# A two-layer graph network on one core: loops written out, node work in four parts, placing products moved

**Trace summary.** How to read it: one execution, slowest core, us unless ns; L and a number is a source line. 1 busy time by engine, 2 the same in 40 slices (tenths; PEclk the granted TensorE clock), 3 DMA queues, 4 the chain that set the end, 5 groups by cost and what they waited for, 6 DMA issues and landing times. The chain is left out here.

```text
span 3622.0 us, 80596 instructions
## 1 busy us (share of the span) xinstructions
PE 2361.1 (65%) x28686; PEld 1969.6 (54%) x28686; DVE 2691.1 (74%) x7882; ACT 818.5 (23%) x2133; POOL 2326.7 (64%) x2318
## 2 busy tenths in 40 slices
PE   4246665555556666555566666568888888888885
PEld 3134444434344444434444545368878887888884
DVE  5347776666667777666777774788988988889996
ACT  1001111101011111110111111234444444444442
POOL 1777777777777777777777750046656665666664
PEclk9867666666667676666666775589999999999998
DMA  3356555555556555555655550034434444444432
GB/s 71 91 142 153 131 129 128 129 128 129 129 136 151 137 129 129 129 128 128 154 141 129 131 133 1 0 116 142 141 130 143 141 142 131 141 141 143 142 135 86
DMA packets 174896, 451.90 MB, mean 125 GB/s; under 512 B 78204, under 2 KB 86172, under 8 KB 156460
## 3 DMA queue, kind: packets, MB, share of 16 engines
q1 hardware_dynamic: 116552, 393.72, 37.5%
q0 software_dynamic: 51712, 53.25, 7.4%
q10 hardware_dynamic: 6372, 1.41, 0.2%
HBM read 383.50 MB, written 64.73 MB: 124 GB/s over the span
## 5 line engine op out<-in xcount | busy, mean ns | idle before, releaser
L406 POOL DMA_INDIRECT gathered<-a_table,block_ids x1612 | 1586.0, 984 | 560.0 <-issue 491.3
L1064 POOL TENSOR_TENSOR messages<-messages 128x476 f32<-128x476 f32 x343 | 336.7, 982 | 564.8 <-DVE messages L1109 564.8
L597 DVE TENSOR_TENSOR messages<-messages 128x256 f32<-128x256 f32 (+1 forms) x441 | 184.3, 418 | 499.6 <-ACT messages L446 487.1
L445 ACT ACTIVATE messages<-before_relu 128x256 f32<-128x256 f32 (+1 forms) x441 | 167.6, 380 | 1529.0 <-PE before_relu L505 1526.9
L505 PE MATMUL before_relu<-rows_of_a,identity_f 128*128 128x256 f32 (+1 forms) x882 | 322.9, 454 | 258.8 <-DMA rows_of_a<-a_rows_by_edge 258.8
L988 PE MATMUL kv_up<-qkv_parts,gathers 128*128 128x128 bf16 x7203 | 461.5, 220 | 0.0
L1067 POOL TENSOR_TENSOR messages<-messages 128x476 f32<-128x476 f32 x343 | 398.9, 1163 | 62.1 <-POOL messages L1064 62.1
L988 PEld LDWEIGHTS kv_up<-qkv_parts,gathers 128*128 128x128 bf16 x7203 | 410.7, 98 | 0.0
L1025 ACT COPY scatter<-scatter_turned 128x896 bf16<-128x896 bf16 x343 | 310.9, 907 | 365.0 <-PE scatter_turned L975 365.0
L1084 DVE TENSOR_SCALAR gathers<-id_rows_spread,iota_part_from 128x1792 bf16<-128x1792 bf16 x343 | 384.8, 1122 | 4.6 <-DMA id_rows_spread<-id_rows 4.6
L997 PE MATMUL sums<-messages,scatter 128*128 128x204 bf16 x2401 | 278.1, 254 | 166.3 <-POOL messages L1067 166.3
(11 more groups left out here) (176 smaller groups left out, 3610.2 us busy)
## 6 DMA issues: line engine op xcount, KB each, us to landing
id_rows_spread<-id_rows SPq DMA_DIRECT2D x343, 448.0 KB, 3.6
edges_turned<-edge SPq DMA_DIRECT2D x196, 560.0 KB
rows_of_a<-a_rows_by_edge SPq DMA_DIRECT2D x49, 1120.0 KB
a_rows_by_edge<-gathered SPq DMA_DIRECT2D x44, 1120.0 KB, 4.3
gathered<-a_table,block_ids POOLq DMA_INDIRECT x1612
qkv_table<-qkv_parts SPq DMA_DIRECT2D x50, 144.0 KB, 3.5
a_rows_by_edge<-gathered SPq DMA_DIRECT2D x4, 576.0 KB, 2.8
a_table<-a_rows SPq DMA_DIRECT2D x13, 128.0 KB, 2.0
```

The lines of the kernel that those rows point to most:

```text
L406: pool.indirect_dma_start(GB[s][:, k * F:k * F + F], None, atable, bass.IndirectOffsetOnAxis(block_ids[s][:, k:k + 1], 0)).then_inc(s_gb[s ...
L1064: pool.tensor_tensor(m[:, :, 1, :], m[:, :, 0, :], top[:, :, 0, :], ALU.subtract).then_inc(s_r1, 1)
```

**Starting point.**

| what | value |
|---|---|
| median of the runs | 3619.58 us |
| profiled execution, time / span | 3623.79 / 3622.0 us |
| busy PE / VectorE / ScalarE / GpSimd | 65% / 74% / 23% / 64% |
| mean granted TensorE clock | 0.786 |
| first gather of layer 0 / start of the last | 70.95 / 2147.2 us |
| last row of layer 0 kept | 2205.92 us |
| first transpose of `nodes` / first of layer 1 | 2223.68 / 2378.4 us |
| last row of layer 1 kept | 3588.36 us |
| first output store issued | 3612.11 us |

**Computes.**

```python
h = relu(layernorm(x))
z = concat(h[src], edge_attr)                       # layer 0
m = relu(z @ W1 + b1) @ W2 + b2
n = segment_sum(m, dst) / max(degree, 1) + h
x = x + gamma * layernorm(n) + beta
h = relu(layernorm(x))
q, k, v = h[src] @ Wq, h[dst] @ Wk, h[dst] @ Wv     # layer 1, 4 heads of 16
e = exp(clip(sum_d(q * k), -10, 10))
x = x + segment_sum(e / (segment_sum(e, src)[src] + 1e-8) * v, src)
```

**Patch.**

`PARTS` cuts the 49 tiles into 12, 12, 12 and 13. `prepare` loads x and normalizes it by part, counts the sampled ids first, and loads the ids of the first two gather blocks. In `layer0` PE, ScalarE and VectorE have all 49 windows written out (SyncE was so already, and GpSimd's gathers keep their loop); a window's 35 placing products leave the gaps between its groups and stand ahead of the third chunk of ranks of the next window, with two buffers for `OH`, `OHv` and `RK`. `nodes` runs by part, with the projections of one part between the norms of the next; the f32 copy of q, k and v moves from VectorE to ScalarE. In `layer1` four engines have the turns written out (SyncE keeps its loops). `finish` divides and stores by part.

```diff
+PARTS = [(0, 12), (12, 24), (24, 36), (36, NT)]
-PAIR = 12 * PER
+PAIR = 2 * PER
...  prepare, SyncE, VectorE, PE
+            for c, (a, e) in enumerate(PARTS):
+                whole = min(e, NT - 1)
+                sp.dma_start(t["x"][:, a:whole, :], x[a * P:whole * P, :].rearrange("(t p) f -> p t f", p=P)).then_inc(s_x[c], 16)
+                if c == 0:
+                    sp.dma_start(si[:, :], sampled).then_inc(s_s, 16)
...
+            for m in range(2):
+                sp.dma_start(t["block_ids"][m][:, :], src[P * WT * m:P * WT * (m + 1)].rearrange("(p k) -> p k", k=WT)).then_inc(t["ids_in"][m], 16)
...
-            v.wait_ge(s_x, 32)
-            layer_norm(v, link, t["x"], t["h"], sq, st, s_h, s_sqrt, 1)
...
+            for c, (a, e) in enumerate(PARTS):
+                v.wait_ge(s_x[c], 32 if e == NT else 16)
+                layer_norm(v, link, t["x"], t["h"], sq, st, s_h, s_sqrt, c + 1, a, e)
...
-            pe.wait_ge(s_h, 5)
...
+                if g in (0, 3, 6, 9):
+                    pe.wait_ge(s_h, 5 * (g // 3 + 1))
...  layer0, PE
+                    if c == 2 and not first:
+                        placing(n - 1, 1 - s)
...
             def window(n, s, half):
                 bring(n, s)
+                if isinstance(n, int) and n == NT - 1:
+                    placing(n, s)
                 for g in range(NGR):
                     sums(n, s, half, g)
                     if g:
-                        placing(n, g - 1)
                         add(n, g - 1)
-                placing(n, NGR - 1)
                 add(n, NGR - 1)
...
-            for n in range(3):
+            for n in range(NT):
                 window(n, n % 2, n // 2)
-            with pe.Fori(0, (NT - 3) // 2) as o:
-                window(o * 2 + 3, 1, o + 1)
-                window(o * 2 + 4, 0, o + 2)
...  nodes, VectorE
+            average(0)
+            norms(0, lambda k: None)
+            for c in range(1, len(PARTS)):
+                first = pairs[c - 1][0]
+
+                def pair_before(k):
+                    rest_of(first + k)
+                    if k:
+                        low_of(first + k - 1)
+
+                average(c)
+                norms(c, pair_before)
+                low_of(first + 5)
...  layer1, the same on PE, ScalarE, GpSimd and VectorE
-            with pe.Fori(0, TURNS) as o:
+            for o in range(TURNS):
...  finish, SyncE
+            for c, (a, e) in enumerate(PARTS):
+                whole = min(e, NT - 1)
+                sp.wait_ge(s_done, c + 1)
+                sp.dma_start(out[a * P:whole * P, :].rearrange("(t p) f -> p t f", p=P), t["x"][:, a:whole, :]).then_inc(s_o, 16)
```

More of the change, by code:

```diff
@@ L41 @@
 MW = F + 2
-assert sum(RC) == WT and NT % 2 == 1 and sum(BLOCKS) == ET
+assert sum(RC) == WT and NT % 2 == 1 and [e for a, e in PARTS[:-1]] == [3 * QT, 6 * QT, 9 * QT] and BLOCKS[1] == WT and sum(BLOCKS) == ET
 def last_block(n):
@@ L117, in gnn @@
         t["sum"] = t["out"][:, :, 0:MW]
-        prepare(nc, t, x, sampled, w1, b1, w2, b2, gamma, beta, wq, wk, wv, atable)
+        t["block_ids"] = [sb(f"block_ids{n}", [P, WT], I32) for n in range(2)]
+        t["ids_in"] = [keep.enter_context(nc.semaphore(f"block_ids_in{n}")) for n in range(2)]
+        prepare(nc, t, x, src, sampled, w1, b1, w2, b2, gamma, beta, wq, wk, wv, atable)
         layer0(nc, t, src, dst, edge, atable, a_rows, id_rows)
@@ L142, in _, with prepare @@
             sp.wait_ge(s, 16)
-def prepare(nc, t, x, sampled, w1, b1, w2, b2, gamma, beta, wq, wk, wv, atable):
+def prepare(nc, t, x, src, sampled, w1, b1, w2, b2, gamma, beta, wq, wk, wv, atable):
     with ExitStack() as ctx:
@@ L162, in prepare @@
         pa = [pb(f"a_sum{n}", [P, QT * F]) for n in range(2)]
-        names = ("x_in", "weights_in", "sampled_in", "x_zeroed", "iotas", "v", "constants", "below_ready", "below_up", "rooted", "h_ready",
+        s_x = [sem(f"x_in{n}") for n in range(len(PARTS))]
+        names = ("weights_in", "sampled_in", "x_zeroed", "iotas", "v", "constants", "below_ready", "below_up", "rooted", "h_ready",
                  "turned", "hT_ready", "a_summed", "a_kept", "a_out")
-        s_x, s_w, s_s, s_xz, s_iota, s_v, s_c, s_b, s_pc, s_sqrt, s_h, s_tr, s_hT, s_pa, s_a, s_out = (sem(n) for n in names)
+        s_w, s_s, s_xz, s_iota, s_v, s_c, s_b, s_pc, s_sqrt, s_h, s_tr, s_hT, s_pa, s_a, s_out = (sem(n) for n in names)
         block = ctx.enter_context(nc.Block())
@@ L255, in _ @@
             pe.wait_ge(s_c, 1)
-            pe.wait_ge(s_h, 5)
+            pe.wait_ge(s_b, 1)
+            pe.matmul(pc[:, :], t["ones"][:, 0:1], below[:, :], start=True, stop=True).then_inc(s_pc, 1)
             pe.wait_ge(s_w, 16 * 13)
             for g in range(NA + 1):
+                if g in (0, 3, 6, 9):
+                    pe.wait_ge(s_h, 5 * (g // 3 + 1))
                 if g < NA:
@@ L272, in _, with layer_norm @@
                     last.then_inc(s_pa, 1)
[L273 to L285, removed]
+def layer_norm(v, link, x, y, sq, st, s_h, s_sqrt, roots, a=0, e=NT):
+    full = [P, e - a, F]
+    b = lambda c: c.rearrange("p (t a) -> p t a", a=1).to_broadcast(full)
+    link(v.tensor_reduce(st[:, 0, a:e], x[:, a:e, :], AX.X, ALU.add))
+    link(v.tensor_scalar(st[:, 0, a:e], st[:, 0, a:e], 1.0 / F, None, ALU.mult))
+    link(v.tensor_tensor(y[:, a:e, :], x[:, a:e, :], b(st[:, 0, a:e]), ALU.subtract))
+    link(v.tensor_tensor(sq[:, a:e, :], y[:, a:e, :], y[:, a:e, :], ALU.mult))
+    v.tensor_reduce(st[:, 1, a:e], sq[:, a:e, :], AX.X, ALU.add).then_inc(s_h, 4)
     v.wait_ge(s_sqrt, roots)
-    link(v.reciprocal(st[:, 0, :], st[:, 2, :]))
-    link(v.tensor_tensor(y[:, 0:NT, :], y[:, 0:NT, :], b(st[:, 0, :]), ALU.mult))
+    link(v.reciprocal(st[:, 0, a:e], st[:, 2, a:e]))
+    link(v.tensor_tensor(y[:, a:e, :], y[:, a:e, :], b(st[:, 0, a:e]), ALU.mult))
 def tiles(g):
@@ L302, in layer0 @@
         eT = [sb(f"edges_turned{n}", [P, WIN]) for n in range(2)]
-        block_ids = [sb(f"block_ids{n}", [P, WT], I32) for n in range(2)]
+        block_ids, s_bi = t["block_ids"], t["ids_in"]
         GB = [sb(f"gathered{n}", [P, WT * F]) for n in range(2)]
@@ L314, in layer0 @@
         bins = sb("bin_of", [P, WT], BF16)
-        OH = sb("bin_onehots", [P, WT, NT], BF16)
-        OHv = sb("bin_places", [P, WT, 2, NT], BF16)
+        OH = [sb(f"bin_onehots{n}", [P, WT, NT], BF16) for n in range(2)]
+        OHv = [sb(f"bin_places{n}", [P, WT, 2, NT], BF16) for n in range(2)]
         low = sb("lowest", [P, WT])
@@ L320, in layer0 @@
         rank = sb("rank", [P, WT])
-        RK = sb("rank_onehots", [P, WT, P], BF16)
+        RK = [sb(f"rank_onehots{n}", [P, WT, P], BF16) for n in range(2)]
         cnt = sb("earlier_tiles", [WT, NT], BF16)
@@ L449, in window @@
                 counts(n)
+                if not (isinstance(n, int) and n == 0):
+                    placed(n - 1)
+                if isinstance(n, int) and n == NT - 1:
+                    placed(n)
                 for g in range(NGR):
                     relu(n, s, g)
-                placed(n)
-            for n in range(3):
+            for n in range(NT):
                 window(n, n % 2)
-            with act.Fori(0, (NT - 3) // 2) as o:
-                window(o * 2 + 3, 1)
-                window(o * 2 + 4, 0)
             act.wait_ge(s_pl_out, 32 * NT)
@@ L468, in bring @@
                 for k in range(WT):
-                    last = pe.matmul(pcnt[:, :], later[:, WT - 1 - k:2 * WT - 1 - k], OH[:, k, :], start=(k == 0), stop=(k == WT - 1))
+                    last = pe.matmul(pcnt[:, :], later[:, WT - 1 - k:2 * WT - 1 - k], OH[s][:, k, :], start=(k == 0), stop=(k == WT - 1))
                 last.then_inc(s_cnt, 1)
@@ L482, in bring, with placing @@
                     last.then_inc(s_rk, 1)
[L484 to L493, removed]
+            def placing(n, s):
+                pe.wait_ge(s_rdy, n + 1)
+                if not (isinstance(n, int) and n == 0):
+                    pe.wait_ge(s_row, n)
+                for k in range(WT):
+                    last = pe.matmul(ppl[:, :], OHv[s][:, k, :, :].rearrange("p c n -> p (c n)"), RK[s][:, k, :], start=(k == 0), stop=(k == WT - 1))
+                last.then_inc(s_pl, 1)
             def sums(n, s, half, g):
@@ L559, in decode, with onehots @@
                 linked(v.tensor_tensor(bins[:, :], hi[:, 0, :], out_of[:, :], ALU.add), n, 2)
-            def onehots(n):
-                if not (isinstance(n, int) and n == 0):
-                    v.wait_ge(s_pl, n)
+            def onehots(n, s):
+                if not (isinstance(n, int) and n < 2):
+                    v.wait_ge(s_pl, n - 1)
                 for a, m in PIECES:
-                    last = v.tensor_tensor(OH[:, a:a + m, :], wide(bins[:, a:a + m], m, NT), tall(t["rowb"][:, 0:NT], m, NT), ALU.is_equal)
+                    last = v.tensor_tensor(OH[s][:, a:a + m, :], wide(bins[:, a:a + m], m, NT), tall(t["rowb"][:, 0:NT], m, NT), ALU.is_equal)
```

(230 more changed lines are left out.)

98 lines of the change are left out of this document (35 added, 63 removed).

**After the run.** The edit saved 1.5% of the run time.

The changed kernel takes 3564.01 us (3563.32 to 3565.31, 3 runs) against 3619.58: 55.6 us less, ratio 0.9848, 95% interval 0.9829 to 0.9867. The profiled execution took 3563.32 us with a span of 3561.5 us. First its page: VectorE and GpSimd are as busy as before (2693.3 us where it was 2691.1, and 2321.0 where it was 2326.7), and TensorE makes the same 28686 matmuls, so what went is waiting.

The account below looks back on a forecast made before the run. GpSimd's back-to-back gathers were taken to bound layer 0, so gains had to come mostly outside them. The terms 2 + 17 + 25 + 12 + 5 = 61 us, off 3619.6, gave 3559 us, range 3535 to 3588.

Parts of the forecast that it names:

- Preparing: Before layer 0's gathers: norm in quarters and ids already loaded let the gathers start near 54 us, 17 us earlier.
- Nodes: In `nodes`: PE waits 52.88 us for one long layer norm; splitting it wins about half of that wait, 25 us.
- Layer 1's loop: In layer 1: PE stands still 12.7 us in four places where the loop is entered, turned, left; written out, 12 us.
- Layer 0: Unrolling or moving work on other engines during the gathers gains almost nothing; 2 us allowed in windows behind the last gather.
- Output: At the kernel's end: the store starts only after all arithmetic; three quarters of it overlap, 5 us.
- The way to the other side: In layer 0: longer code and its fetching slow each of 1612 gathers by 0.05 us, costing 81 us; slower: chance 0.04.

**Why the prediction was right, and where its terms were not.**

It said 3559 us, 3535 to 3588, and faster; 3564 us was measured. The main cause is that time outside layer 0's gathers was taken off the chain of stages: preparing 17.2 us, layer 1's loop 18 us, `nodes` 12 us and the output 3 us, beside 8 us in layer 0. For layer 1, `nodes` and layer 0 one part was put back or done alone. Preparing and output were not undone by themselves, but they are the same in every trace: with the change the first gather starts at 53.7 to 53.9 us and `finish` takes 15.7 to 15.8 us (five traces), without it 71.0 us and 18.7 to 18.8 us (three). These terms make 58 us, for 55.6 measured.

- **Preparing, said to be 17 us: 17.2 us.** The forecast started the first gather near 54 us and it started at 53.75. The first quarter let PE begin at 17.06 us instead of 33.03, and the ids were there.
- **Nodes, said to be 25 us: 12 us.** The step that failed was to size the gain by TensorE's wait of 52.9 us and call half of it won. While TensorE waited, VectorE worked. The most that overlap could win was VectorE's idle time. The busy times of the stage show it (us of the stretch; busy PE, PEld, DVE, ACT, POOL; clock, DMA), before, then after:

```profile
2223.60:2373.60 150.00, 82.99 (x294) 62.59 (x294) 104.79 (x115) 38.38 (x92) 0.58 (x1) 0.50 0.00 0
```

```profile
2195.00:2333.20 138.20, 84.84 (x294) 63.56 (x294) 102.19 (x162) 49.77 (x126) 0.58 (x1) 0.50 0.00 0
```

  VectorE idled 150.0 - 104.8 = 45 us, and idles 138.2 - 102.2 = 36 us now. So half of 53 was never to be had by overlap; a fifth of VectorE's 45 was won, 9 us. The other 3 us are less work on VectorE. Its f32 copies of q, k and v had taken 13.7 us and went to ScalarE, and the shorter pieces of the norms took some 11 us of that back:

```profile
L897 DVE COPY qkv_f<-qkv_sum 128x384 f32<-128x384 f32 (+1 forms) x25 | 13.7, 550 | 18.6 <-ACT qkv_parts L851 18.6
```

  Of the 36 us that are left, 27.6 are waits for projections and for averages. In the program's order VectorE reads the next averages only behind a whole norm, and TensorE waits 28.7 us for that; that this holds up VectorE in turn is read from the order, and no run tried another one. The waits in the stage now:

```profile
PE times_w L815 <- DVE y L949: 28.7, 3, 11.2
...
DVE rest L959 <- ACT qkv_f L894: 16.3, 5, 5.8
...
DVE y L949 <- PE times_w L815: 11.3, 6, 2.7
```

- **Layer 1's loop, said to be 12 us: 18 us.** With the loop put back alone, layer 1 takes 1210.7 us in place of 1192.5. The term was TensorE's four "issue" waits (12.7 us), said to be where the loop is entered, turned and left. Both the place and the size were off. The waits stand at the two turns alone, two at each, and a turn costs the stage 9.1 us, where TensorE's own two stops are 6.3 to 7.0 us. What the rest is was not tried; VectorE stops at the same turns, 3.9 us at each. With turns of 14 units in place of 84, layer 1 took 185 us more than written out, 8.4 us for each of 22 turns back, part of which may be the lower granted clock of TensorE there, 0.93 in place of 1.00.
- **Layer 0, said to be worth almost nothing, 2 us: 8 us when done alone in the kernel before**, ratio 0.9978 (0.9969 to 0.9987). The gathers do bind it, first to last 2071.7 against 2076.3 us. What the forecast did not see is that this holds only for VectorE's loop as it lay. With layer 0's loops, placing products and single buffers kept and the rest of the change made, the kernel took 3776 us, ratio 1.0415: slower than before. Writing the windows out gained little by itself, and kept the rest of the change from costing some 200 us. In the kernel before, 27 memsets to a tile that nothing reads, ahead of VectorE's loop, cost 208 us (3831 us, one run): VectorE then stood still 9.56 and 3.88 us at a turn, where it had turned in 0.2 us.
- **Output, said to be 5 us: 3.1 us.** The overlap is worth what was said: from the end of VectorE's last operation to the end of the span it takes 4.4 us in place of 9.9. What the term left out is that the division and sum, cut into quarters, take VectorE 11.4 us in place of 8.9.
- **The way to the other side, gathers slower by 0.05 us each, did not come about**: their mean went from 984 to 979 ns, with 3.72 in place of 2.77 MB on the larger instruction queue.

That nodes fell short by 13 us, and layer 1 and layer 0 came out 12 us above their terms together, is why the sum is so near, and that is luck. What was right is the frame: the gathers bind layer 0, so the gain had to come from the stages around it.

**What to carry to other kernels.**

Bound a gain from overlap by the idle time of the engine that will bind afterwards, not by the wait of the engine that waits today; here a fifth of that idle time was won. Before a wait is priced by place, look up when it happens: four waits were two turns. A loop's price is not a property of its code alone: read the "issue" wait ahead of the first instructions of the turn, and read it again whenever instructions are added ahead of the loop, since 27 of them turned 0.2 us a turn into 14. When one part of a change is undone to learn its worth, do it alone in the old kernel as well: for layer 0 the two answers were 205 and 8 us.

**What the runs showed of the hardware.**

- A loop of VectorE, 292 instructions a turn in the trace, stood still for 0.2 us at a turn or for about 14 us (9.56 and 3.88 in one turn), depending on whether 27 instructions more stood ahead of it. The traffic of one instruction queue went from 0.75 to 1.65 MB, and 0.89 MB of that fell into layer 0: some 39 KB for each of 23 turns. The Trainium skill says in "Runtime: NRT & Kernel Launch", section "Instruction fetch mechanics", that most engines hold 32 KiB of instructions in blocks of 16 KiB, and that a taken branch whose target is outside the two blocks held stalls for a fetch. The traces agree in kind: the same loop is or is not fetched again by where it lies; which block borders it crosses no run here shows.
- In layer 1 a turn of the loop cost the stage 9.1 us with 84 units in the body and 8.4 us with 14 (there at a granted TensorE clock of 0.93, with 84 units at 0.99). TensorE stopped twice at each turn (3.67 and 2.83 us at one with 84 units; 3.5 us on average over 44 stops with 14) and nowhere else in the loop. VectorE stopped 3.9 us at a turn with 84 units and not at all with 14.
- Written out, layer 1 showed no such stop in any trace here (three traces): of VectorE's and TensorE's waits in it none is "issue".
